# Centering of the second half's tokens: from VectorE to GpSimd

### What is the reference?

```python
def _layernorm(x, axis=-1, eps=1e-5):
    m = jnp.mean(x, axis=axis, keepdims=True)
    v = jnp.var(x, axis=axis, keepdims=True)
    return (x - m) / jnp.sqrt(v + eps)
...
xn = _layernorm(x)                                  # x: (4, 4096, 1024)
# attention branch: random features
feats   = 1/sqrt(1024) * AB * exp(xn @ (ab*proj).T - 0.5*sum(xn*xn)*ab*ab)
weights = the same of input_weights                 # (1024, 1024)
s = einsum('bsr,or->bso', feats, weights)
# feed-forward branch, 1024 -> 4096 -> 4096 -> 4096 -> 1024, ternary weights w, scales
h = silu((xn @ w1.T) * w1_s) * ((xn @ w2.T) * w2_s)
h = gelu((h @ h1.T) * h1_s)
h = gelu((h @ h2.T) * h2_s)
g = silu((h @ w3.T) * w3_s)
y = x + s * g
```

### Which lines change?

The four centerings of the second half's tokens in sweep one are issued on GpSimd, all four together right behind the mean, into the same fp32 tile. They wait for the mean and for the loads of the tokens. VectorE's loop beside chunks 3 to 6 keeps the divisions; each division now waits for its centering as well as for the reciprocal root.

```diff
             a = V(lambda: v.tensor_copy(f0, p[bm]), ln[th, "q"])
             free_bank(bm, a)
+            ln[th, "mean"] = a
             ln[th, "m2"] = S(lambda: sc.activation(f1, f0, AF.Square), a)
...
+        def ln_center_aside(th, b, ft, jj):
+
+            f0 = ln[th, "f"][0]
+            js, cs = slice(2 * jj, 2 * jj + 2), slice(th * N, (th + 1) * N)
+            ln[th, "center", jj] = G(lambda: g.tensor_sub(
+                ft(jj), wide(b)[:, js, cs], f0.unsqueeze(1).broadcast_to([128, 2, N])),
+                ln[th, "mean"], ln[th, "x", jj])
...
             ln[th, "xn", jj] = V(lambda: v.tensor_mul(wide(bx)[:, js, cs], ft(jj),
                                                       f2.unsqueeze(1).broadcast_to([128, 2, N])),
-                                 ln[th, "rstd"])
+                                 ln[th, "rstd"], ln[th, "center", jj])
...
             ln_mean(1, *lnf[3:6])
+            for jj in range(4):
+                ln_center_aside(1, b_x, ft[1], jj)
             head_gate(2, head_scale(2, bk, m[2]))
             ln_var(1)
             ln_rstd(1)
             for i in range(3, 8):
                 c = chunk(i, 0, {2 * jj: [ln[0, "xn", jj]] for jj in range(4)} if i == 3 else {})
                 if i < 7:
-                    ln_center(1, b_x, ft[1], i - 3)
                     ln_divide(1, b_xn, ft[1], i - 3)
                 gate(*c)
```

### What did one profiled run look like?

One profiled execution on the slowest core, in us unless ns is written; L12 is line 12 of the kernel. 1 busy time (PEld: TensorE's weight loads), 2 busy tenths in 40 slices (PEclk: granted clock), 3 DMA queues, 4 the chain that ended last, 5 costly groups with the idle time before them and its releaser, 6 DMA issues.

```text
span 2349.4 us, 30088 instructions; the slowest of 8 cores (2345.9 to 2349.4 us)
## 1 busy us (share of the span) xinstructions
PE 2328.7 (99%) x10744; PEld 1051.5 (45%) x10744; DVE 1174.6 (50%) x1400; ACT 442.1 (19%) x624; POOL 228.7 (10%) x393
## 2 busy tenths in 40 slices
PE   8999999999999999999999999999999999999998
PEld 3444444444444444444444444444444444444443
DVE  5677543434634343453664777534434543433465
ACT  4222111111111111111623222111111111111111
POOL 1000000000000000012040000000000000000000
PEclk9999999999999999999999999999999999999999
DMA  7656576665856666598533445565655756565598
GB/s 113 111 83 90 77 108 94 99 104 90 156 91 108 94 99 103 90 196 131 105 108 91 87 75 89 88 108 84 110 92 101 155 92 108 85 111 91 100 196 206
DMA packets 92306, 253.69 MB, mean 108 GB/s; under 512 B 9856, under 2 KB 28416, under 8 KB 91904
## 3 DMA queue, kind: packets, MB, share of 16 engines
q0 software_dynamic: 57168, 192.96, 53.3%
q1 hardware_dynamic: 34992, 58.81, 8.1%
HBM read 415.31 MB, written 29.36 MB: 189 GB/s over the span
## 4 chain that ended last, share of the span: by engine, by line
PE 94%; DVE 4%; DMA 1%; issue 1%; ACT 0%; DVEq 0%; POOL 0%; ACTq 0%; POOLq 0%
PE pb L161 92%; DMA wring<-w3p 1%; DVE blk L348 1%; PE pb L381 0%; PE pb L411 0%; DMA blk<-xT 0%; DVE blk L330 0%; DVE blk L329 0%; DVE blk L331 0%; DVE blk L333 0%; DVE blk L332 0%; PE pb L240 0%; PE pb L241 0%; DVE blk L268 0%; DVE blk L279 0%
## 5 line engine op out<-in xcount | busy, mean ns | idle before, releaser
L161 PE MATMUL pb<-blk,wring 128*128 128x512 bf16 x9904 | 2139.5, 379 | 3.6 <-DVE blk L348 1.7
L161 PEld LDWEIGHTS pb<-blk,wring 128*128 128x128 bf16 x9904 | 968.2, 98 | 1174.4 <-issue 9.2
L520 DVE TENSOR_TENSOR wring<-wring 128x2048 bf16<-128x2048 bf16 x216 | 264.7, 1225 | 227.7 <-PE pb L161 167.5
L587 DVE TENSOR_TENSOR tmp<-pb,tmp 128x512 f32<-128x512 f32 x72 | 49.8, 692 | 363.6 <-PE pb L161 362.7
L527 DVE TENSOR_TENSOR wring<-wring 128x2048 bf16<-128x2048 bf16 x144 | 176.4, 1225 | 15.4 <-DVE stg L622 0.5
L643 ACT ACTIVATE blk<-tmp,cols 128x512 bf16<-128x512 f32 x128 | 92.4, 722 | 399.5 <-DVE tmp L587 227.0
L643 ACT ACTIVATE blk<-pb,cols 128x512 bf16<-128x512 f32 x64 | 44.0, 687 | 605.8 <-PE pb L161 605.8
L161 PE MATMUL pb<-blk 128*128 128x512 bf16 x640 | 138.6, 379 | 0.0
L190 POOL DMA_DIRECT2D wring<-h1p x128 | 67.6, 528 | 709.0 <-PE pb L161 708.3
L190 POOL DMA_DIRECT2D wring<-h2p x128 | 67.7, 529 | 705.9 <-PE pb L161 684.2
L565 DVE TENSOR_TENSOR tmp<-pb,tmp 128x512 f32<-128x512 f32 x72 | 49.8, 692 | 166.7 <-PE pb L161 165.3
(11 more groups left out here) (90 smaller groups left out, 662.3 us busy)
## 6 DMA issues: line engine op xcount, KB each, us to landing
wring<-h1p POOLq DMA_DIRECT2D x128, 512.0 KB, 7.1
wring<-h2p POOLq DMA_DIRECT2D x128, 512.0 KB, 7.4
wring<-w12p POOLq DMA_DIRECT2D x64, 512.0 KB, 8.2
wring<-w3p POOLq DMA_DIRECT2D x32, 512.0 KB, 9.8
blk<-xT SPq DMA_DIRECT2D x32, 256.0 KB, 6.9
y<-blk SPq DMA_DIRECT2D x32, 256.0 KB, 3.6
blk<-xT POOLq DMA_DIRECT2D x16, 256.0 KB, 21.1
s_hbm<-blk SPq DMA_DIRECT2D x16, 256.0 KB, 2.2
```

The costliest lines, as they stand in the source:

```text
L161: ii = t.matmul(p[bk], lhs, rhs, start=(not onto and i == 0), stop=(i == n - 1), skip_group_check=onto)
L520: tok = V(lambda: v.tensor_add(wring[:, so, :], wring[:, slots[ka][0], :], wring[:, slots[kb][0], :]), *toks, slots[ka][1], slots[kb][1])
L587: a = V(lambda: v.tensor_add(tb, p[bb], ta), m, vv, t_free.get(2 * par + 1))
```

### How long did it take before?

| | |
|---|---|
| time, median of 3 | 2350.55 us (2350.49 to 2809.52) |
| the profiled execution, time | 2350.42 us |
| the profiled execution, span of the slowest core | 2349.4 us |
| TensorE matmul busy | 2328.7 us (99%) |
| VectorE busy | 1174.6 us (50%) |
| ScalarE busy | 442.1 us (19%) |
| GpSimd busy | 228.7 us (10%) |
| chain that ended last | TensorE 94%, VectorE 4%, DMA 1%, issue 1% |

### What was expected?

TensorE, busy for 99% of the span, was taken to bound the kernel; 2.6 us of stall plus 1.7 us of clock gave 4.3 us, perhaps some tenths more. Predicted: 2346.0 us, range 2343.8 to 2350.6.

### Did it help?

New time over old: 0.9986, so close to no change.

The kernel takes 2347.15 us after the change (median of 42 runs), against 2350.57 us before (median of 42): 3.42 us less. The ratio is 0.9986, with a 95% interval of [0.9981, 0.9991]. The medians are taken over all runs; the ratio and its interval leave out runs in which the cores of a die showed a clearly lower mean clock, and such runs lift a median of few runs by some tenths of a us.

The account below looks back on a forecast made before the run.

Parts of the forecast that it names:

- The stall counted at 2.6 us: Third piecewise chunk of the second half, waiting for gate 6's PSUM banks: 2.6 us of idle TensorE would vanish.
- some tenths from small gaps: Possible extra gain on top of the 4.3 us sum: perhaps some tenths of a us from small gaps.
- The clock counted at 1.7 us: After the stall, 10.50 us at granted clock 0.84: a loss of about 1.7 us against full clock, to be regained.
- Gate 6 done "by about 54 us": With centerings off VectorE, gate 6 should end by about 54 us, ahead of TensorE's need.
- A round of product and division: VectorE's loop without centerings: about 2.2 us per gate and division, against about 3.4 us of TensorE per chunk.
- GpSimd's centerings counted at 2.5 to 4.5 us each: Doubled from GpSimd's 512-column additions (1264 to 2252 ns): four in 10 to 18 us, at the median ending near 51.5 us.
- the way to a slower kernel: VectorE slows GpSimd to 5 us or more per centering; gate 6's banks held past 58 us; time 2354 us.

### Why was the prediction right, and one term too large?

**The main cause of the 3.42 us is one wait.** The third of the piecewise chunks on the second half needs the PSUM banks of gate 6, and VectorE's product of that gate stood behind a centering and a division. TensorE idled 2.63 us for it on every core before, and not at all on seven of eight cores after. The stretch from the start of chunks 3 to 7 on the first half to the first matmul after the piecewise chunks fell from 30.53 us on most cores to 27.62 us. With only the order changed, gate 6 ahead of the last centering and division and all the work still on VectorE, the kernel took 2347.94 us and this stretch 27.87 us. So the place and the mechanism that the prediction gave, TensorE waiting for gate 6's banks behind VectorE's centering and division, were right, and the engine that does the centering is not what pays.

**The stall counted at 2.6 us: right, and "some tenths from small gaps" right by luck.** The stretch lost 2.91 us on five cores, 0.28 us more than the stall's 2.63 us. No small gaps made that up. The idle time is counted from the modelled end of the last matmul; from start to start, at 0.216 us a matmul, the stall itself was 2.91 us (the ninth matmul could have started at 56.79 us and started at 59.70 us, core 0 before).

**The clock counted at 1.7 us: this term was mis-sized, and it is the step that failed.** The prediction took the granted clock of 0.84 from the slowest core and charged its cost to the kernel in full. For that core it was right: the stretch was 32.22 us there, 1.69 us more than on the cores at full clock. But only two cores of eight were like that; the other six kept full clock through the same stall of 2.63 us. In the mean of the cores the clock was worth 0.42 us. With 2.91 us from the stall, and 0.14 us lost to the one core that still waited after the change, that makes the 3.19 us by which the mean stretch shrank, where 4.3 us and perhaps some tenths were forecast; the time of the slowest core gained 3.42 us. That this is a little more fits a slowest core that was often one with a lowered clock. In the 30 executions of the kernel before that the ratios of the experiments use, the slowest core had a mean granted clock of 0.997, and not 0.998, in 27, while of all cores 49% had it. This points that way and doesn't prove it: three cores had 0.997 in the profiled execution and yet full clock in the stretch.

**Gate 6 done "by about 54 us": too early, though still in time.** On core 0 after the change its product ended 18.51 us after the start of the stretch, which on the clock of the slowest core before (start at 36.57 us) is 55.1 us. A round of product and division took 2.39 us undisturbed (products at 49.62, 52.01 and 54.41 us), not 2.2 us, and GpSimd held the first two divisions for 0.94 us in all. TensorE needs the banks 18.99 us after the start and goes on 0.14 us after the product's end, so the slack was an estimated 0.3 us, where an end at 54 us would have left about 1.4 us.

**GpSimd's centerings counted at 2.5 to 4.5 us each: too slow.** They took 2.14 us, and up to 2.89 us where VectorE held them. The row that they were scaled from holds such waits too: of its 16 additions (1264 to 2252 ns for half the columns) those of 2.00 us ran beside VectorE's centerings and divisions, and those with none beside them took 1.26 or 1.27 us. Even twice that is 2.5 us; the additions read fp32 and the centerings bf16, and no run separates this from the cost of one operation. The pieces were ready early and the conclusion, in time for the divisions, stood. By the Trainium skill ("GPSIMD Engine Reference", Elementwise — side-by-side cycle accounting) an addition of two fp32 inputs of 2048 columns takes GpSimd 1.96 times as long as VectorE; with one bf16 input and 1024 columns the trace has 2.14 against 1.23 us, 1.7 times.

**Work of GpSimd beside VectorE: not in the sum, and it costs on one core.** The prediction named it only as the way to a slower kernel, and the other way round: VectorE would slow GpSimd to 5 us or more for a centering. What cost time was GpSimd holding VectorE. A GpSimd operation on SBUF held a VectorE operation with two SBUF inputs until it ended: the product of gate 2 took 2.73 us instead of 0.75 us on one core, and with an estimated 0.3 us of slack at gate 6 that was enough for 0.94 us of waiting and a stretch of 28.72 us. With two long centerings in place of four the product was held on all eight cores (2.41 us) and TensorE waited 0.48 to 0.71 us again on all. Added to the kernel before, with nothing taken from VectorE, the same two operations made it 4.0 us slower (2354.81 against 2350.79 us). With the second half's centering left out altogether the stretch was 27.62 us, not shorter than after the change, so on seven cores the hold cost TensorE nothing.

### What carries over to other kernels?

When a wait for an engine is on the chain, look first at what stands ahead of the awaited operation in that engine's order: moving one gate ahead of work that is needed later gave 2.66 of 2.91 us without another engine. Read a cost that comes from the clock on all cores before it goes into a sum; one core's row may be the exception that made it the slowest. Before work goes to GpSimd, list VectorE's operations with two SBUF inputs that will run beside it, above all short ones ahead of a chain, and keep the GpSimd operations short: no hold here lasted longer than the operation that held. Then look at the slack of the wait that was removed; with 0.3 us left, one hold brings it back.

### What did the runs show of the hardware?

- The same stall had two outcomes for the clock. After 2.63 us of idle TensorE the granted clock, read over 53 to 72 us, stayed at 1.00 (2.4 GHz) on six cores and was 0.91 on two, from a time at 1.2 GHz (core 6 had 0.50 of full speed from 60.5 to 62.5 us). After idle times of 0.48 to 0.94 us it stayed at 1.00 on all nine cores that had one; after two waits of together 4.3 us or more it fell on all eight (0.82, on one core 0.91).
- The hold between a GpSimd operation on SBUF and a VectorE operation with two SBUF inputs goes by whole operations: a product of 0.75 us took 2.41 us behind a centering of 4.09 us that had begun 2.24 us earlier, and a VectorE centering of 1.23 us took 4.14 us behind one that had begun 1.2 us earlier. The operation with an input in PSUM ran beside them in its usual 0.69 us.
- Two such operations that start 0.05 us apart by the trace, the VectorE one ahead, may be served either way: VectorE first on seven cores, GpSimd first on one, in the same execution. The starts in the records don't tell the winner; the durations do.
